# Attention logits by Strassen's seven block products, with Chebyshev tiles streamed and y double-buffered

**Profile.** The page is one execution under the profiler, slowest core; times in us unless marked ns, Lnnn a source line. Parts: engine busy times, 40 slices in busy tenths (PEclk is TensorE's granted clock), DMA queues, the critical chain, the costliest instruction groups (busy, mean ns, idle before and its releaser), DMA issues. The chain is left out here.

```text
span 3098.1 us, 58662 instructions
## 1 busy us (share of the span) xinstructions
PE 2934.8 (95%) x22216; PEld 1983.1 (64%) x22216; DVE 1963.7 (63%) x2687; ACT 1316.9 (43%) x1660; POOL 941.3 (30%) x959
## 2 busy tenths in 40 slices
PE   5899979999999999999999999999999999977999
PEld 4566645666666676666667666667666666654665
DVE  3777765666656666656666665666665666659652
ACT  3666644444444444444434444444444444423221
POOL 2233212232232323222323323232322232323553
PEclk9899989999999999999999999999999999988999
DMA  6444432121221212121212122121212121214331
GB/s 240 176 144 150 151 132 75 41 75 50 69 72 53 72 41 81 41 72 49 73 41 71 50 71 72 53 72 41 81 41 72 50 72 41 74 52 125 105 109 53
DMA packets 169252, 247.91 MB, mean 80 GB/s; under 512 B 18566, under 2 KB 114950, under 8 KB 168654
## 3 DMA queue, kind: packets, MB, share of 16 engines
q1 hardware_dynamic: 166286, 223.27, 22.6%
q0 software_dynamic: 2752, 21.34, 1.8%
HBM read 175.35 MB, written 69.21 MB: 79 GB/s over the span
## 5 line engine op out<-in xcount | busy, mean ns | idle before, releaser
L1036 PE MATMUL p_b<-vt_split,sig 128*128 128x512 f16 x6144 | 1352.5, 380 | 4.4 <-POOL sig L869 4.4
L1036 PEld LDWEIGHTS p_b<-vt_split,sig 128*128 128x128 f16 x6144 | 602.7, 98 | 704.9 <-issue 7.2
L1063 PEld LDWEIGHTS p_d<-y_split,p_split 128*128 128x128 f16 x9216 | 766.0, 98 | 35.2 <-issue 4.3
L1063 PE MATMUL p_d<-y_split,p_split 128*128 128x192 f16 x9216 | 783.6, 246 | 4.3 <-DVE p_split L919 4.3
L919 DVE TENSOR_TENSOR p_split<-p_k,p_split 128x1024 f16<-128x1024 f32 x384 | 594.3, 1573 | 71.8 <-ACT p_split L972 71.8
L909 DVE SCALAR_TENSOR_TENSOR p_k<-cheb,fac,p_c 128x1024 f32<-128x1024 f32 x384 | 478.5, 1274 | 8.8 <-PE p_c L1046 8.8
L875 POOL TENSOR_TENSOR hold<-conv,x_res 128x192 f32<-128x192 f32 x128 | 76.1, 595 | 1234.8 <-ACT conv L987 1234.8
L979 ACT ACTIVATE e_t<-p_b,nmx,fac 128x1024 f32<-128x1024 f32 x128 | 154.2, 1205 | 692.5 <-DVE nmx L928 692.5
L899 DVE SCALAR_TENSOR_TENSOR z<-p_a,fac,bs_tile 128x512 f32<-128x512 f32 x256 | 180.4, 746 | 405.6 <-PE p_a L1024 400.1
L972 ACT ACTIVATE p_split<-p_k 128x1024 f16<-128x1024 f32 x384 | 390.1, 1047 | 25.3 <-DVE p_k L909 8.8
L869 POOL TENSOR_TENSOR sig<-z,sig 128x1024 f16<-128x1024 f32 x128 | 284.7, 2224 | 371.7 <-ACT sig L966 369.4
(11 more groups left out here) (195 smaller groups left out, 2225.4 us busy)
## 6 DMA issues: line engine op xcount, KB each, us to landing
bs_tile<-in_bs SPq DMA_DIRECT2D x128, 512.0 KB, 3.6
y_scratch<-yt SPq DMA_DIRECT2D x128, 288.0 KB, 2.1
y_split<-y_scratch SPq DMA_DIRECT2D x128, 288.0 KB, 4.8
xf<-in_x SPq DMA_DIRECT2D x16, 768.0 KB, 5.0
cheb<-in_cheb POOLq DMA_DIRECT2D x3, 4096.0 KB, 23.4
x_res<-in_x SPq DMA_DIRECT2D x128, 96.0 KB, 2.0
x_scratch<-hold SPq DMA_DIRECT2D x128, 96.0 KB, 1.6
x<-x_scratch SPq DMA_DIRECT2D x64, 192.0 KB, 3.0
```

The costliest lines, as they stand in the source:

```text
L1036: last = nc.tensor.matmul(p_b[:, 512 * c:512 * c + 512], sig[:, j % 2, w, t], vt[:, m, t, 512 * c:512 * c + 512], start=(t == 0 and w == 0 ...
L1063: last = nc.tensor.matmul(p_d[:, j % 2, 0:C], pkx[:, w, k, t], yx[:, t, m, k * C:(k + 1) * C], start=(t == 0 and k == 0 and w == 0 and m = ...
```

**Old kernel.**

| | before |
|---|---|
| median of 3 runs | 3096.34 us (3094.05 to 3101.74) |
| profiled execution, its own time | 3099.79 us |
| its span | 3098.1 us |
| PE, TensorE matmul, busy | 2934.8 us (95%), 22216 matmuls |
| DVE, VectorE, busy | 1963.7 us (63%) |
| ACT, ScalarE, busy | 1316.9 us (43%) |
| POOL, GpSimd, busy | 941.3 us (30%) |
| DMA | 247.91 MB in 169252 packets, mean 80 GB/s |

**Task.**

```python
prod_s = jnp.einsum('bnt,btm->bnm', lhs_s, rhs_s)
S = jnp.einsum('nm,bmv->bnv', Vs, jax.nn.sigmoid(prod_s + bs))   # the logits
S = jax.nn.softmax(S, axis=1)
rhs_c = jnp.einsum('kij,bij,bift->kbjft', cheb, S, x_tat)
out = jax.nn.relu(jnp.einsum('kbjft,kfo->bjot', rhs_c, Theta))
```

**Patch.** Two column tiles (a pair) are taken together. With the inner dimension m and the row n each cut in halves, the pair's logits are a 2x2 by 2x2 block product. It is formed from seven block products in place of eight (the Winograd form of Strassen's scheme), each of 4 x 3 matmuls of 128x512. GpSimd forms the four combined left factors of each pair (zs and the overwritten z); ScalarE and GpSimd split seven factors of 512 columns. The seven right factors of Vs are formed once, in stage 1. On the result side ScalarE copies the first product out, VectorE adds two partial sums and three final sums, with the row maximum taken in the same instruction as a final sum. SBUF no longer holds the Chebyshev matrices: stage 1 fetches their rows three at a time for the maximum, stage 2 fetches the column tile of each k before each mask, in every batch. y has two buffers and is loaded a batch ahead. The hardware loop holds two batches (7 iterations) where it held one (14). The convolution goes by k, with a wait for each k. The order of work on every engine is new.

```diff
...
+V_B11, V_B21, V_B22, V_T1, V_T2, V_T3, V_T4 = range(7)
+A_11, A_12, A_22, A_S1, A_S2, A_S4, A_S3 = range(7)
...
-cheb = msb("cheb", [P, K, NT, N])
-vt = msb("vt_split", [P, 2, NT, N], f16)
+vt = msb("vt_split", [P, 7, 2, NT // 2, HN], f16)
...
+    vstage = sb("v_stage", [P, NT, N])
+    vtmp = sb("v_tmp", [P, 2, HN])
+    cring = sb("cheb_rows", [P, K, N])
...
+            def load_cheb(k, d):
+                sp.dma_start(cring[:, k], cheb_t[d, k]).then_inc(s_ck[k], 16)
+            for k in range(K):
+                load_cheb(k, 1)
...
+                if not (isinstance(d, int) and d == 0):
+                    after = 0 if isinstance(d, int) and d == NT - 1 else d + 1
+                    wait(sp, s["chmax"], 3 * d - 2 + 2 * par)
+                    for k in ((0,), (2, 1))[par]:
+                        load_cheb(k, after)
...
+                    nc.gpsimd.tensor_tensor(v_part(t, V_T4), v_part(t, V_B21), v_part(t, V_T2),
+                                            ALU.subtract).then_inc(s["vc"], 1)
+                if i <= VT:
+                    t = i - 1
+                    pool.wait_ge(s["vmax"], NT)
...
+                    nc.gpsimd.tensor_tensor(v_part(t, V_T3), v_part(t, V_B22), v_part(t, V_T1),
+                                            ALU.subtract).then_inc(s["vc"], 1)
+                    pool.wait_ge(s["vc"], 4 * t + 1)
+                    nc.gpsimd.tensor_tensor(v_part(t, V_T1), v_part(t, V_T1), v_part(t, V_B11),
+                                            ALU.subtract).then_inc(s["vc"], 1)
+                    pool.wait_ge(s["vc"], 4 * t + 2)
+                    nc.gpsimd.tensor_tensor(v_part(t, V_T2), v_part(t, V_B22), v_part(t, V_T1),
+                                            ALU.subtract).then_inc(s["vc"], 1)
...
+            v_combine(1)
+            for d in (1, 2):
+                for par in range(2):
+                    x_low(2 * d + par, par)
+                    v_combine(2 * d + par)
+                load_w(d)
...
+            def v_low(t, f):
+                dve.wait_ge(s["vh"], 7 * t + f + 1)
+                nc.vector.scalar_tensor_tensor(vt[:, f, 1, t, :], v_part(t, f), fac[:, 4:5], vt[:, f, 0, t, :],
                                                ALU.mult, ALU.subtract).then_inc(s["vl"], 1)
...
+    PRODUCTS = ((A_11, V_B11, BA, True, False), (A_S2, V_T2, BB, True, True), (A_12, V_B21, BA, False, True),
+                (A_S1, V_T1, BC, True, False), (A_S4, V_B22, BC, False, True), (A_S3, V_T3, BB, True, False),
+                (A_22, V_T4, BB, False, True))
+    M1, M6, M2, M5, M3, M7, M4 = range(7)
+    def batches(eng, cycle, begin):
+        begin()
+        for r in range(4):
+            cycle(0, r, 0)
+        with eng.Fori(0, (B - 2) // 2) as d:
+            for r in range(4):
+                cycle(2 * d + 1, r, 1)
+            for r in range(4):
+                cycle(2 * d + 2, r, 0)
+        for r in range(4):
+            cycle(B - 1, r, 1)
...
+            def load_ch(b, j, ks):
+                for k in ks:
+                    wait(sp, s_pk, 3 * (8 * b + j) - 2 + k)
+                    sp.dma_start(ch[:, k], a["cheb"][:, k, :, j * P:(j + 1) * P]).then_inc(s_ch[k], 16)
+            def load_y(b, bp):
+                for t in range(NT):
+                    sp.dma_start(yx[:, bp, t], y_d[b, :, t]).then_inc(s_y[bp], 16)
...
+            def cycle(b, r, bp):
+                q = 4 * b + r
+                load_ch(b, 2 * r, (0, 1))
...
+                load_ch(b, 2 * r, (2,))
...
+                        wait(sp, s_conv, 24 * b)
+                        load_y(b + 1, 1 - bp)
+                if not (isinstance(b, int) and b == B - 1 and r >= 2):
+                    for i in range(2):
+                        wait(sp, s_z, 4 * q + 6 + 2 * i)
+                        load_bs(r + 2, i)
+                if r == 2 and not (isinstance(b, int) and b == B - 1):
...
+                load_ch(b, 2 * r + 1, (0, 1))
...
+                sp.dma_start(xres[:, 1], x_b[b, :, 2 * r + 1]).then_inc(s_xres[1], 16)
+                load_ch(b, 2 * r + 1, (2,))
...
+            def low(q, par, f, src):
+                wait(pool, s_hi, 7 * q + f + 1)
+                if f >= A_S1:
+                    wait(pool, s_comb, 4 * q + {A_S1: 1, A_S3: 2, A_S2: 3, A_S4: 4}[f])
+                nc.gpsimd.tensor_tensor(sig[:, par, f, 1], src, sig[:, par, f, 0], ALU.subtract).then_inc(s_lo, 1)
+            def combine(q):
+                wait(pool, s_sig, 2 * q + 2)
+                wait(pool, s_lo, 7 * q)
+                nc.gpsimd.tensor_tensor(zs[:, :], z[:, 1, 0], z[:, 1, 1], ALU.add).then_inc(s_comb, 1)
+                wait(pool, s_comb, 4 * q + 1)
+                nc.gpsimd.tensor_tensor(z[:, 1, 0], z[:, 0, 0], z[:, 1, 0], ALU.subtract).then_inc(s_comb, 1)
+                wait(pool, s_comb, 4 * q + 2)
+                wait(pool, s_lo, 7 * q + 1)
+                nc.gpsimd.tensor_tensor(z[:, 0, 0], zs[:, :], z[:, 0, 0], ALU.subtract).then_inc(s_comb, 1)
+                wait(pool, s_comb, 4 * q + 3)
+                wait(pool, s_lo, 7 * q + 2)
+                nc.gpsimd.tensor_tensor(z[:, 0, 1], z[:, 0, 1], z[:, 0, 0], ALU.subtract).then_inc(s_comb, 1)
...
+            def factors(q, par, meanwhile):
+                low(q, par, A_11, z[:, 0, 0])
+                low(q, par, A_12, z[:, 0, 1])
+                combine(q)
+                low(q, par, A_22, z[:, 1, 1])
+                low(q, par, A_S1, zs[:, :])
+                low(q, par, A_S2, z[:, 0, 0])
+                meanwhile()
+                low(q, par, A_S4, z[:, 0, 1])
+                low(q, par, A_S3, z[:, 1, 0])
...
+            def first_sum(q):
+                wait(dve, s_t1, q + 1)
+                wait(dve, s_mm, 7 * q + M6 + 1)
+                wait(dve, s_exp, 2 * q)
+                nc.vector.tensor_tensor(row[:, 0], p_l[:, BB], t1[:, :], ALU.add).then_inc(s_u, 1)
+            def second_sum(q):
+                wait(dve, s_mm, 7 * q + M5 + 1)
+                wait(dve, s_u, 2 * q + 1)
+                nc.vector.tensor_tensor(row[:, 1], p_l[:, BC], row[:, 0], ALU.add).then_inc(s_u, 1)
+            def max_11(q):
+                wait(dve, s_mm, 7 * q + M2 + 1)
+                nc.vector.tensor_reduce(mx[:, 0:1], p_l[:, BA], AX.X, ALU.max).then_inc(s_cmax, 1)
+            def joined():
+                nc.vector.tensor_copy(mx[:, 4:5], fac[:, 6:7])
+            def logits_12(q):
+                wait(dve, s_mm, 7 * q + M3 + 1)
+                wait(dve, s_cmax, q + 1)
+                joined()
+                nc.vector.tensor_tensor_reduce(p_l[:, BC], p_l[:, BC], row[:, 0], 1.0, mx[:, 0:1], ALU.add, ALU.max,
+                                               mx[:, 1:2]).then_inc(s_c, 1)
+            def logits_22(q):
+                wait(dve, s_mm, 7 * q + M7 + 1)
+                wait(dve, s_u, 2 * q + 2)
+                joined()
+                nc.vector.tensor_tensor_reduce(row[:, 1], p_l[:, BB], row[:, 1], 1.0, -3.0e38, ALU.add, ALU.max,
+                                               mx[:, 2:3]).then_inc(s_c, 1)
+            def logits_21(q):
+                wait(dve, s_mm, 7 * q + M4 + 1)
+                wait(dve, s_c, 3 * q + 2)
+                joined()
+                nc.vector.tensor_tensor_reduce(row[:, 0], p_l[:, BB], row[:, 0], 1.0, mx[:, 2:3], ALU.add, ALU.max,
+                                               mx[:, 3:4]).then_inc(s_c, 1)
+            def shift(q, i):
+                wait(dve, s_c, 3 * q + 1 + 2 * i)
+                wait(dve, s_exp, 2 * q - 1 + i)
+                nc.vector.tensor_tensor(nmx[:, i:i + 1], mx[:, 1 + 2 * i:2 + 2 * i], fac[:, 6:7], ALU.mult).then_inc(s_nmax, 1)
...
-            def slot(b, j, first, last):
+                nc.vector.tensor_scalar(oscale[:, i:i + 1], rden[:, i:i + 1], fac[:, 3:4], None, ALU.mult).then_inc(s_osc, 1)
+            def cycle(b, r, bp):
+                q = 4 * b + r
+                n = 8 * b + 2 * r
+                first, last = is_first(b, r), is_last(b, r)
+                if not first:
+                    mask(n - 1, 0)
+                    mask(n - 1, 1)
+                    low(n - 1, 0)
+                first_sum(q)
+                if not first:
+                    low(n - 1, 1)
+                    mask(n - 1, 2)
+                max_11(q)
                 if not last:
-                    add_bs(b + (j + 1) // NT, (j + 1) % NT)
+                    add_bs(q + 1, 0, 0)
                 if not first:
-                    mask(b - (j == 0), (j - 1) % NT)
-                row_max(b, j)
-                row_scale(b, j)
+                    low(n - 1, 2)
+                second_sum(q)
+                if not last:
+                    add_bs(q + 1, 0, 1)
+                logits_12(q)
+                shift(q, 0)
+                if not last:
+                    add_bs(q + 1, 1, 0)
+                logits_22(q)
+                if not last:
+                    add_bs(q + 1, 1, 1)
+                row_scale(n, 0)
```

(208 more changed lines are left out.)

270 lines of the change are left out of this document (138 added, 132 removed).

**Forecast.** It took TensorE to bound the kernel where the change acts: 166 us saved less 154 us of waits leaves about 12; 3096 - 12 - 15 (seams) + 10 (stage 1) = 3079, called 3080 us, 8 in 10 between 3010 and 3175.

**After the run.** Slower: a run takes 4.5% more time than it did.

| | before | after |
|---|---|---|
| median | 3099.04 us | 3239.91 us |
| ratio | | 1.045, 95% interval 1.0431 to 1.0468 |
| profiled execution, its own time | 3099.79 us | 3244.4 us |
| its span | 3098.1 us | 3242.7 us |
| mean granted clock of TensorE | 0.979 | 0.946 |

The page of the kernel after: busy us (share of the span), instructions; then groups with busy us, mean ns | idle before, releaser. They answer to the earlier trace rows.

The account below looks back on a forecast made before the run.

Parts of the forecast that it names:

- The saving: Stage 2 logits: 12 of 96 matmuls fewer per pair of tiles, 2.6 us, or 166 us over 64 pairs.
- The step that failed: Before the last third of a first tile's convolution: VectorE needs 9.3 to 10.1 us, TensorE has 8.6 us other work.
- strongest way to the other side: GpSimd slows low halves beyond 1.58 us, sums cost more; waits 4 us a pair, about 3175 us; chance of slower 0.34.
- The loop's seams: Stage 2 hardware loop: a seam costs 2.1 us in each batch; half as many iterations save about 15 us.
- Stage 1: Forming the seven right factors in stage 1 adds an estimated 10 us.
- The Chebyshev loads: Stage 2 loads arrive in time, since each has over 8 us between a mask and the next.
- The wait before the fifth product: From M6's end to M3's start: VectorE needs about 7 us, TensorE has only 5.7 us of work.

Follow-up runs that it names:

- version with better orders: Kernel after with the transposes before the convolution of the tile before and VectorE's second partial sum before the last low half: 3093.49 us, ratio 0.998 to the kernel before.

**Why the prediction was wrong.**

The prediction was 3080 us (3010 to 3175): 166 us less work for TensorE, of which new waits would give back nearly all. The kernel took 3239.9 us, 4.5% more than before. The 160 us between the two are, within a few us, four terms: waits of TensorE (3.4 us a pair of tiles in place of 2.4, 66 us), TensorE's clock (59 us), the seams of the hardware loop, where it jumps back to its start (22 us), and stage 1 (13 us).

**The saving was right.** A pair of tiles has 12 of 96 matmuls of 128x512 fewer, 2.6 us. A pair at full clock took 36.1 us, of which 3.4 us are waits; the rest, 32.7 us, is the 35.25 us of before less 2.6.

**The step that failed: the size of TensorE's wait before the last third of a tile's convolution.** VectorE multiplies the transposed tile with three Chebyshev tiles (the masks) and splits each product; its part of the split is the low half, the float32 value less its float16 high half. The prediction counted this chain of three masks, three low halves and a sum at 9.3 to 10.1 us against 8.6 us of other work of TensorE, a wait of about 1.1 us. It was 2.28 us. The chain was the right one; it took 10.35 us and began 0.4 us after TensorE's other work, which the prediction left out. The low halves in it had been put at 1.23 to 1.58 us each, 3.7 to 4.7 us together, and took 5.55 us. The prediction had their time from a kernel in which GpSimd subtracted once per tile, for 2.2 us. In the changed kernel GpSimd forms four combined factors and seven low halves of its own per pair, most of them at that very time.

**The main cause of the loss: GpSimd's subtractions slow the low halves of VectorE on which TensorE now waits.** With GpSimd's subtractions cut to 64 of 512 columns, and the order of work and all waits kept, the low halves took 1.25 us, the wait 0.2 us, and the kernel 3033.8 us, 206 us less than the change and 2.1% less than before. This prices all of the slowing. Part of it was there before: in a tile of the kernel before three low halves took 4.68 us, but TensorE did not wait for them. How much of the 206 us the added subtractions alone account for was not tried. The prediction named this mechanism as its strongest way to the other side, with low halves beyond 1.58 us, waits of 4 us a pair and 3175 us. The waits came to 3.4 us against 2.4 in its sum; what carried the time beyond 3175 us was the clock, which that rival did not have either.

The Trainium skill, SBUF — State Buffer, in the section on SBUF's two separate sides, says that VectorE and GpSimd lock one pair of ports against each other for a whole instruction, also where VectorE reads two operands from SBUF and GpSimd reads SBUF. The traces agree: the low half reads two SBUF tiles and took 1.25 us beside short GpSimd work and 2.02 us when it began 0.22 us after a GpSimd subtraction of 1.15 us, ending 1.09 us after it; the mask, with one operand in PSUM, took 1.28 us with GpSimd's full subtractions and with the short ones.

**The step that was missing: the clock.** The prediction worked with full clock throughout. In 44 of 63 pairs TensorE's granted clock fell to 1.2 GHz for 3.4 us behind the wait, 1.35 us lost each time, 59 us in all. With the transposes moved ahead of the convolution of the tile before, which left 0.9 us of that wait, no pair outside the loop's seams but the first had such a fall, and the kernel took 3110.0 us. But a wait of this length does not always bring a fall: with the loop written out and the wait still at 2.0 us only 10 pairs had one.

**The loop's seams had the wrong sign.** The prediction took the 2.1 us of a seam from the kernel before and let half as many iterations save 15 us. But a seam of the new loop cost 7.4 us (36.1 us against 41.9 to 45.1 us), 44 us in all against 37 us before. Writing the loop out took 58 us off the version with better orders, in which the clock between the seams was full already, and 83 us off the changed kernel; there 34 fewer falls of the clock are about 46 us of it. In the trace a seam holds idle time of TensorE (2.4 and 1.8 us at one of them) and a stretch of lower clock. Before, the loop began with a short low-rank product and transposes; now it begins with a product on which VectorE and ScalarE wait, and its body is twice as long. Which of these makes the seam dearer was not tried. The Trainium skill, Runtime: NRT & Kernel Launch, in the section on instruction fetch, says that a taken branch whose target lies outside the pages held at the moment breaks the sequential fetch of instructions and stalls the engine. The traces agree in that the issue waits of TensorE were gone without the loop; no trace shows the fetch itself.

**Stage 1 was mis-sized:** 23 us measured, 10 us estimated. The same two engines meet there: three low halves of Vs took 4.50 us together, with GpSimd subtracting, where two others took 1.41 us. This was read from the trace and not tried; the cause stays open.

**The Chebyshev loads were judged rightly.** With 381 of 384 of them left out the kernel took 3236.7 us, as good as unchanged.

**The wait before the fifth product** (M3, which needs VectorE's second partial sum; 1.3 us by the prediction's sum) was 1.15 us from start to start in pairs at full clock. In the version with the transposes first, 1.0 us of idle time stood there; with the second partial sum placed earlier it was 0.7 us, and 16 us were gained.

What stays open is what decides in which pair a wait of 2 us lowers the clock.

**What to carry to other kernels.**

An exchange of TensorE work for VectorE and GpSimd work must be priced with both engines running: take the duration of a VectorE operation from rows in which GpSimd is as busy as it will be, not from a mean. The mean low half was 1.57 us in both kernels, a mix of 1.2 and 2.3 us; what counts is which of them TensorE waits for. Draw the in-order chain of each engine through one period, and look first at the order: moving the eight transposes, one step of TensorE's program, gave back 130 of the 141 us, although the low halves themselves grew slower. With the two orders and the loop written out the seven products are worth 2.0% (3035.7 us).

**What was not expected of the hardware.**

- VectorE's subtraction of 128x1024 with two SBUF operands took 1.25 us beside short GpSimd work, 2.02 us beside one GpSimd subtraction, and 1.815 us in the mean in a stretch in which GpSimd was busy 376 of 600 us; GpSimd's add of 128x192 went from 0.59 to 1.56 us beside it.
- A wait of 2.1 us in a TensorE that is otherwise full was followed by 3.4 us at 1.2 GHz in 44 of 63 pairs, one of 2.0 us without the hardware loop in 10 of 63; behind one of 0.9 us, outside the loop's seams, no pair but the first had such a fall.
- A jump back of the loop with two batches of instructions cost 4 to 10 us over the five versions that have it, nearly always with a stretch of lower clock; the one with one batch cost about 2.3 us, and about 4.1 us with such a stretch.
- 201 MB more from HBM, the Chebyshev tiles in 512-byte rows, at 139 GB/s in place of 61 from 1000 to 1600 us: with 381 of the 384 tile loads left out the time was the same.
